# A graph layer on one core: three banks for transposed one-hots, one for sums, and two engines' orders rearranged

## The chip, the cores and the metric

One Trainium2 chip, one of its cores. The metric is the device time of one execution in microseconds (us), as the median of several runs. Lower is better.

## What is computed

The reference, cut to what matters:

```python
x_i, x_j = x[dst], x[src]                       # x: 100000 x 48, 25000 edges, dst sorted
tmp = concatenate([x_i, x_j, edge_attr], axis=1)   # 25000 x 128
h = relu(tmp @ W1 + b1)                         # 128 hidden
msg = h @ W2 + b2                               # 48
out = segment_sum(msg, dst, num_segments=100000)
return layernorm(x + out, axis=-1)              # all in float32
```

## The kernel before

**Tiling.** The 100,000 nodes are cut into blocks of 384 nodes (`BLOCK`), three blocks make a super group ("group" below; `SUPER` is 3), and there are 88 groups (`NS`), the last two smaller. A block's edges are a stretch of at most 128 rows of the sorted edges. An edge table in device memory is filled first: GpSimd gathers x[src] for 196 tiles of 128 edges by indirect DMA (L823), SyncE writes them out with the attributes (L737), and four groups ahead of use it loads each block's 128 rows into `cat` (L762). In front of all that lies a set-up of some 30 us that finds where each block's edges begin.

**One group.** Its steps, each of which takes the group g, are:

- VectorE makes three one-hots (`make_onehot`, L1187), a 128 x 384 matrix of edges by nodes for each block, in bfloat16.
- TensorE transposes them, three transposes a block (`turn_block`, L909), into a PSUM bank, and ScalarE copies each block to `onehot_t` (L983). There are two such banks, so the third block uses the first one's bank.
- TensorE picks x[dst] with them (`fetch_xdst`, L874 and L877, 18 matmuls). It works on the upper halves of x and on bytes of the lower halves, which ScalarE casts beforehand (`cast_bytes`, L1024). ScalarE puts the result into `cat` (`place_xdst`, L1007 and L1008).
- TensorE transposes `cat` (`turn_cat`, L903), ScalarE copies it (`copy_cat`, L971), TensorE multiplies by W1 (`hidden`, L946), ScalarE applies bias and relu (`relu`, L999), TensorE multiplies by W2 (`messages`, L936 and L939), ScalarE copies the messages (`copy_msg`, L978).
- VectorE splits the messages into three bfloat16 parts (`less_high_msg`, L1168, and `less_middle_msg`, L1175, which needs the result of the first), and TensorE sums them by node with the one-hots (`sums`, L892, 27 matmuls) into one of two banks `sum_ps`.
- The layer norm: VectorE totals x (`total_x`, L1145), centres it (`centre`, L1154), adds the sums (`add_sums`, L1162). ScalarE squares (`square`, L1014), VectorE totals the squares (`total_squares`, L1205), ScalarE takes the root (`root`, L1030), VectorE inverts and scales (`invert`, L1213, `scale`, L1221), and SyncE stores pairs of groups (L783). Inputs `xs` are loaded in pairs (L774), once `add_sums` has freed their slots.

**The order of work.** Each engine has an order written by hand, as a list of (lag, step). `walk` goes through rounds t and issues for each entry the step for group t - lag:

```python
for t in range(min(k for k, stage in stages), NS + max(k for k, stage in stages)):
    for k, stage in stages:
        if 0 <= t - k < NS:
            stage(t - k, *divmod(t - k, BODY))
```

So (2, sums) does the sums of the group two behind, and (-1, turn_onehots) the transposes of the next. Every step waits on semaphores for its inputs and for the release of its buffers. The three lists are at L949 (TensorE), L1033 (ScalarE) and L1223 (VectorE). TensorE does the first two blocks of the next group's one-hots ahead of `hidden` and the third behind it (`turn_last_onehot`), where the first block's bank has been copied; ScalarE copies the third at the end of its round. `sums` waits for `msg_split`, counted by `less_middle_msg`, and for `summed`, counted by `add_sums`, of the group two before.

Of the kernel before, what the change touches and what calls it, by code (L numbers as in the profile page):

```python
# [385 lines left out]
def gnn_resnorm_kernel(nc, x, src, dst, edge_attr, W1, b1, W2, b2, out):  # L386
# [69 lines left out]
    with ExitStack() as ctx:  # L456
# [82 lines left out]
        rstd = sb("rstd", [P, SMALL, SUPER * J])  # L539
        onehot_ps = [bank[i][:, :].bitcast(BF16) for i in range(2)]  # L540
        cat_ps, hid_ps, xdst_ps, msg_ps = bank[2], bank[3], bank[4], bank[5]
        sum_ps = bank[6:8]

# [79 lines left out]
        def first_block(g):  # L623
            return FULL if g == NS - 1 else g * SUPER
# [211 lines left out]
        def _(pe):  # L836
# [44 lines left out]
            def sums(g, r, v):  # L881

                n, blocks, jj = shape_of(g)
                ps, t, m = sum_ps[v % SMALL], v % SMALL, slice(0, blocks * D)
                msg_parts = upper_half(msg[:, t, m]), upper_half(msg_rest[:, t, m]), msg_low[:, t, m]
                pe.wait_ge(msg_split, g + 1)
                if g >= SMALL:
                    pe.wait_ge(summed, g - SMALL + 1)
                for k in range(blocks):
                    for j in range(jj):  # L890
                        for i, part in enumerate(msg_parts):
                            last = pe.matmul(ps[0:n, (k * jj + j) * D:(k * jj + j + 1) * D], onehot[:, v, k, j * n:(j + 1) * n],  # L892
                                             part[:, k * D:(k + 1) * D], start=(k == 0 and j == 0 and i == 0),
                                             stop=(k == blocks - 1 and j == jj - 1 and i == PARTS - 1))
                last.then_inc(sum_done, 1)
# [9 lines left out]

            def turn_block(g, v, k):
                n, blocks, jj = shape_of(g)
                for j in range(jj):
                    last = pe.transpose(onehot_ps[k % 2][0:n, j * P:(j + 1) * P], onehot[:, v, k, j * n:(j + 1) * n],  # L909
                                        ident_b[:, :])  # L910
                last.then_inc(onehot_turned, 1)

            def turn_onehots(g, r, v):

                n, blocks, jj = shape_of(g)
                pe.wait_ge(onehot_ready, g + 1)
                if g >= 1:
                    pe.wait_ge(onehot_t_ready, first_block(g))
                for k in range(min(blocks, 2)):
                    turn_block(g, v, k)  # L920

            def turn_last_onehot(g, r, v):

                n, blocks, jj = shape_of(g)
                if blocks == SUPER:
                    pe.wait_ge(onehot_t_ready, first_block(g) + 1)
                    turn_block(g, v, 2)

# [14 lines left out]
            def hidden(g, r, v):  # L943
# [13 lines left out]
        def _(act):  # L957
# [21 lines left out]

            def copy_block(g, v, k):  # L980
                n, blocks, jj = shape_of(g)
                act.wait_ge(onehot_turned, first_block(g) + k + 1)
                act.activation(onehot_t[0:n, v % SMALL, k, 0:jj * P].bitcast(I32), onehot_ps[k % 2][0:n, 0:jj * P].bitcast(I32),  # L983
                               ACT.Copy).then_inc(onehot_t_ready, 1)

            def copy_onehots(g, r, v):
                n, blocks, jj = shape_of(g)
                for k in range(min(blocks, 2)):
                    copy_block(g, v, k)

            def copy_last_onehot(g, r, v):
                n, blocks, jj = shape_of(g)
                if blocks == SUPER:
                    copy_block(g, v, 2)

# [31 lines left out]
            def root(g, r, v):  # L1027
# [13 lines left out]
        def _(dve):  # L1041
# [95 lines left out]
            dve.tensor_scalar(general[:, :], general_f[:, :], 0.5, None, ALU.is_gt).then_inc(general_done, 1)  # L1137
            def sums_of(g, t):
                n, blocks, jj = shape_of(g)
                return sum_ps[t][0:n, 0:blocks * jj * D].rearrange("p (m d) -> p m d", d=D)  # L1140

# [16 lines left out]
            def add_sums(g, r, v):  # L1158

                dve.wait_ge(sum_done, g + 1)  # L1160
                dve.wait_ge(centred, g + 1)
                dve.tensor_tensor(by_node(ys, g, v), sums_of(g, v % SMALL), by_node(ys, g, v), ALU.add).then_inc(summed, 1)  # L1162

# [51 lines left out]
            def scale(g, r, v):  # L1215
# [36 lines left out]
```

## Time and profile before

| | |
|---|---|
| Time, median of 3 runs | 409.97 us (409.09 to 411.42) |
| The profiled execution's own time | 408.79 us |
| Its span, first to last instruction | 406.7 us |
| Busy: VectorE, TensorE, ScalarE, GpSimd | 92%, 86%, 85%, 52% of the span |
| Mean granted TensorE clock | 0.993 of full speed |
| Data moved by DMA | 66.87 MB, 164 GB/s on average |

The profile shows one execution. PE is TensorE's matmuls, PEld its weight loads, DVE is VectorE, ACT is ScalarE, POOL is GpSimd, SPq is SyncE's DMA queue. In a timeline, a row has the start in us from the span's start, the length in us, engine, line, operation, output<-input with shapes, a count where several were merged, and in brackets the engine's idle time before it with what ended it. An engine takes up its next instruction a little before the last one's recorded end, so starts are the better measure of how long an instruction holds its engine.

### The profile page before, as it was taken

How to read it: one execution, taken by the hardware profiler on the slowest of the kernel's cores; microseconds unless marked ns; L12 is line 12 of the kernel's file. 1: busy time of each engine (PE TensorE's matmuls, PEld its weight loads, DVE VectorE, ACT ScalarE, POOL GpSimd, SP SyncE). 2: the span in 40 equal slices, each digit the busy share in tenths (PEclk: the TensorE clock that was granted, in tenths of full speed). 3: DMA queues.
4: the chain of work that ended last, by engine and by line, in shares of the span. 5: the costliest groups of instructions: out<-in, count | busy, mean ns of one | idle time of the engine just before them, and what ended most of it. 6: DMA issues, size and time to landing. Idle time of an engine off the chain costs nothing.

```text
span 406.7 us, 15841 instructions
## 1 busy us (share of the span) xinstructions
PE 351.3 (86%) x5756; PEld 290.0 (71%) x5756; DVE 373.6 (92%) x1030; ACT 345.7 (85%) x967; POOL 211.4 (52%) x210
## 2 busy tenths in 40 slices
PE   3137989999999999999999999999999999999993
PEld 2025778778787777877778787787877778787772
DVE  6805899999999999999999999999999999999996
ACT  1025899999999999999999999999999999999993
POOL 5777777777777777777777777770000000000000
PEclk9999999999999999999999999999999999999997
DMA  6336879799778988988889987997686877856113
GB/s 141 79 61 118 176 139 216 183 192 175 162 180 191 202 173 174 208 200 186 170 184 216 199 161 173 194 226 149 150 173 178 192 159 166 214 139 175 48 46 108
DMA packets 164946, 66.87 MB, mean 164 GB/s; under 512 B 94525, under 2 KB 164866, under 8 KB 164866
## 3 DMA queue, kind: packets, MB, share of 16 engines
q1 hardware_dynamic: 153706, 59.62, 63.4%
q0 software_dynamic: 6272, 4.83, 9.2%
q10 hardware_dynamic: 4888, 1.38, 1.5%
q8 instruction: 47, 0.77, 0.8%
q14 instruction: 33, 0.27, 0.2%
HBM read 38.46 MB, written 27.33 MB: 162 GB/s over the span
## 4 chain that ended last, share of the span: by engine, by line
ACT 35%; DVE 27%; PE 16%; issue 10%; DMA 5%; SPq 3%; POOL 3%; ACTq 0%; DVEq 0%
PE bank L946 11%; ACT x_bytes L1024 10%; ACT cat_t L971 6%; ACT hid_t L999 5%; DVE ys L1221 5%; DVE onehot L1187 4%; ACT onehot_t L983 4%; DVE sq_total L1205 4%; DVE ys L1162 4%; ACT cat L1008 4%; DVE total L1145 3%; POOL rows L823 3%; DVE ys L1154 3%; ACT std L1030 2%; DMA edge_table<-rows 2%
## 5 line engine op out<-in xcount | busy, mean ns | idle before, releaser
L823 POOL DMA_INDIRECT rows<-in_x_dram,src_cols x196 | 208.8, 1065 | 62.1 <-issue 59.5
L983 ACT ACTIVATE onehot_t<-bank 128x192 int32<-128x192 int32 (+1 forms) x261 | 76.7, 331 | 42.6 <-PE bank L909 40.3
L1187 DVE TENSOR_SCALAR onehot<-node_of,cat 128x384 bf16<-128x384 f16 x260 | 94.8, 366 | 16.4 <-DMA cat<-edge_table 16.4
L946 PE MATMUL bank<-cat_t,w 128*128 128x384 f32 (+1 forms) x176 | 80.4, 538 | 22.7 <-ACT cat_t L971 22.5
L909 PEld LDWEIGHTS bank<-ident_b,onehot 128*128 128x128 bf16 (+1 forms) x782 | 58.7, 99 | 48.9 <-issue 30.0
L909 PE MATMUL bank<-ident_b,onehot 128*128 128x128 bf16 (+1 forms) x782 | 73.0, 221 | 16.1 <-DVE onehot L1187 16.0
L1024 ACT ACTIVATE x_bytes<-xs 128x864 bf16<-128x864 uint8 (+1 forms) x88 | 80.2, 912 | 6.5 <-DMA xs<-in_x_dram 6.5
L877 PE MATMUL bank<-x_bytes,onehot_t 128*128 128x96 bf16 (+1 forms) x782 | 76.9, 204 | 0.0
L874 PE MATMUL bank<-xs,onehot_t 128*128 128x48 bf16 (+1 forms) x782 | 74.9, 186 | 1.4
L939 PE MATMUL bank<-w2c,hid_t 128*128 128x48 f32 x522 | 70.8, 271 | 0.0
L892 PE MATMUL bank<-msg,onehot 128*128 128x48 bf16 (+1 forms) x782 | 69.0, 184 | 2.0 <-DVE msg_low L1175 1.8
L892 PE MATMUL bank<-msg_rest,onehot 128*128 128x48 bf16 (+1 forms) x782 | 68.8, 183 | 0.0
L892 PE MATMUL bank<-msg_low,onehot 128*128 128x48 bf16 (+1 forms) x782 | 68.8, 183 | 0.0
L874 PEld LDWEIGHTS bank<-xs,onehot_t 128*128 128x128 bf16 (+1 forms) x782 | 58.1, 96 | 12.2
L939 PEld LDWEIGHTS bank<-w2c,hid_t 128*128 128x128 f32 x522 | 64.9, 191 | 0.0
L892 PEld LDWEIGHTS bank<-msg,onehot 128*128 128x128 bf16 (+1 forms) x782 | 62.5, 96 | 2.6 <-DVE msg_low L1175 2.4
L892 PEld LDWEIGHTS bank<-msg_rest,onehot 128*128 128x128 bf16 (+1 forms) x782 | 61.3, 96 | 0.0
L892 PEld LDWEIGHTS bank<-msg_low,onehot 128*128 128x128 bf16 (+1 forms) x782 | 61.1, 96 | 0.0
L877 PEld LDWEIGHTS bank<-x_bytes,onehot_t 128*128 128x128 bf16 (+1 forms) x782 | 59.0, 97 | 0.3 <-issue 0.2
L1162 DVE TENSOR_TENSOR ys<-bank,ys 128x432 f32<-128x432 f32 (+1 forms) x88 | 52.1, 592 | 5.3 <-PE bank L892 5.1
L1221 DVE TENSOR_TENSOR ys<-ys,rstd 128x432 f32<-128x432 f32 (+1 forms) x88 | 53.0, 602 | 3.0
L946 PEld LDWEIGHTS bank<-cat_t,w 128*128 128x128 f32 x176 | 26.4, 189 | 37.9 <-ACT cat_t L971 37.4
(102 smaller groups left out, 621.8 us busy)
## 6 DMA issues: line engine op xcount, KB each, us to landing
out_dram<-ys SPq DMA_DIRECT2D x43, 432.0 KB
xs<-in_x_dram SPq DMA_DIRECT2D x41, 432.0 KB
cat<-edge_table SPq DMA_DIRECT2D x261, 40.5 KB
edge_table<-rows SPq DMA_DIRECT2D x65, 121.5 KB
rows<-in_x_dram,src_cols POOLq DMA_INDIRECT x196
rows<-in_edge_attr_dram SPq DMA_DIRECT2D x28, 96.0 KB
xs<-in_x_dram ACTq DMA_DIRECT2D x2, 432.0 KB
rows<-in_edge_attr_dram ACTq DMA_DIRECT2D x1, 384.0 KB, 4.9
```

Source lines behind the costliest of these rows:

```text
L823: pool.indirect_dma_start(rows[:, t, 0:D], None, x[:, :], bass.IndirectOffsetOnAxis(ap=src_cols[:, t:t + 1], axis=0)).then_inc(xsrc_in[s], 16)
L874: pe.matmul(xdst_ps[:, k * D:(k + 1) * D], selected, high[:, m * D:(m + 1) * D], start=(k == 0 and j == 0), stop=False)
L877: last = pe.matmul(xdst_ps[:, first:first + D * PIECES], selected, low[:, m * D * PIECES:(m + 1) * D * PIECES], start=False, stop=(k == bl ...
L892: last = pe.matmul(ps[0:n, (k * jj + j) * D:(k * jj + j + 1) * D], onehot[:, v, k, j * n:(j + 1) * n], part[:, k * D:(k + 1) * D], start=( ...
L909: last = pe.transpose(onehot_ps[k % 2][0:n, j * P:(j + 1) * P], onehot[:, v, k, j * n:(j + 1) * n], ident_b[:, :])
L939: last = pe.matmul(msg_ps[:, k * D:(k + 1) * D], hid_t[:, v % SMALL, k * P:(k + 1) * P], w2c[:, :], start=False, stop=(k == blocks - 1))
L946: pe.matmul(hid_ps[:, 0:blocks * P], w1[:, :], cat_t[:, v % SMALL, 0:blocks * P], start=True, stop=True).then_inc(hid_done, 1)
L983: act.activation(onehot_t[0:n, v % SMALL, k, 0:jj * P].bitcast(I32), onehot_ps[k % 2][0:n, 0:jj * P].bitcast(I32), ACT.Copy).then_inc(oneh ...
L1024: act.activation(x_bytes[0:n, g % CAST_SLOTS, 0:m * PIECES].rearrange("p (m c) -> p m c", c=PIECES), low, ACT.Copy).then_inc(x_cast, 1)
L1162: dve.tensor_tensor(by_node(ys, g, v), sums_of(g, v % SMALL), by_node(ys, g, v), ALU.add).then_inc(summed, 1)
L1187: made = dve.tensor_scalar(onehot[:, v, k, 0:n * jj], nodes[:, 0:n * jj], float((first_block(g) + k) * BLOCK), cat[:, v, k, P:P + 1], ALU. ...
L1221: dve.tensor_tensor(y, y, rstd[0:n, t, 0:m].unsqueeze(2).broadcast_to([n, m, D]), ALU.mult).then_inc(normed, 1)
```

## The change

The one-hots' transposes get three banks, so that each block has its own, and the sums get one bank. TensorE transposes all three blocks ahead of `hidden`, and the step behind it is gone. ScalarE copies the three blocks one after the other at the end of its round; `square` goes from the end of the round (lag 2) to the place behind `relu` (lag 3), and `root` from behind `place_xdst` to behind `copy_msg`. In VectorE's round the first two one-hots come first, side by side; `total_squares` stands behind `total_x`, `centre` behind that, then the third one-hot, `add_sums`, `invert`, `scale`, and at the end the two steps that split the messages, one directly behind the other.

```diff
-        onehot_ps = [bank[i][:, :].bitcast(BF16) for i in range(2)]
-        cat_ps, hid_ps, xdst_ps, msg_ps = bank[2], bank[3], bank[4], bank[5]
-        sum_ps = bank[6:8]
+        onehot_ps = [bank[i][:, :].bitcast(BF16) for i in range(SUPER)]
+        cat_ps, hid_ps, xdst_ps, msg_ps, sum_ps = bank[3:8]
...
             def sums(g, r, v):
...
                 pe.wait_ge(msg_split, g + 1)
-                if g >= SMALL:
-                    pe.wait_ge(summed, g - SMALL + 1)
+                if g >= 1:
+                    pe.wait_ge(summed, g)
...
-            def turn_block(g, v, k):
...
             def turn_onehots(g, r, v):
 
                 n, blocks, jj = shape_of(g)
                 pe.wait_ge(onehot_ready, g + 1)
-                if g >= 1:
-                    pe.wait_ge(onehot_t_ready, first_block(g))
-                for k in range(min(blocks, 2)):
-                    turn_block(g, v, k)
-
-            def turn_last_onehot(g, r, v):
-
-                n, blocks, jj = shape_of(g)
-                if blocks == SUPER:
-                    pe.wait_ge(onehot_t_ready, first_block(g) + 1)
-                    turn_block(g, v, 2)
+                for k in range(blocks):
+                    if g >= 1:
+                        pe.wait_ge(onehot_t_ready, min(first_block(g - 1) + k + 1, first_block(g)))
+                    for j in range(jj):
+                        last = pe.transpose(onehot_ps[k][0:n, j * P:(j + 1) * P], onehot[:, v, k, j * n:(j + 1) * n],
+                                            ident_b[:, :])
+                    last.then_inc(onehot_turned, 1)
...
-            walk(((0, fetch_xdst), (2, sums), (1, messages), (0, turn_cat), (-1, turn_onehots), (0, hidden),
-                  (-1, turn_last_onehot)))
+            walk(((0, fetch_xdst), (2, sums), (1, messages), (0, turn_cat), (-1, turn_onehots), (0, hidden)))
...
             def copy_onehots(g, r, v):
...
+                for k in range(blocks):
+                    act.wait_ge(onehot_turned, first_block(g) + k + 1)
+                    act.activation(onehot_t[0:n, v % SMALL, k, 0:jj * P].bitcast(I32), onehot_ps[k][0:n, 0:jj * P].bitcast(I32),
+                                   ACT.Copy).then_inc(onehot_t_ready, 1)
...
-            walk(((1, relu), (0, place_xdst), (3, root), (-1, cast_bytes), (1, copy_msg), (0, copy_cat), (-1, copy_onehots),
-                  (2, square), (-1, copy_last_onehot)))
+            walk(((1, relu), (3, square), (0, place_xdst), (-1, cast_bytes), (1, copy_msg), (3, root), (0, copy_cat),
+                  (-1, copy_onehots)))
...
-            walk(((3, total_squares), (-2, first_onehot), (0, total_x), (2, add_sums), (3, invert), (3, scale),
-                  (-2, second_onehot), (1, less_high_msg), (-2, third_onehot), (1, less_middle_msg), (0, centre)))
+            walk(((-2, first_onehot), (-2, second_onehot), (0, total_x), (3, total_squares), (0, centre), (-2, third_onehot),
+                  (2, add_sums), (3, invert), (3, scale), (1, less_high_msg), (1, less_middle_msg)))
```

## Rows read from the trace of the kernel before

**Rows 1.** The page: the span, and each engine's busy time, share and instructions.
```profile
span 406.7 us, 15841 instructions
PE 351.3 (86%) x5756; PEld 290.0 (71%) x5756; DVE 373.6 (92%) x1030; ACT 345.7 (85%) x967; POOL 211.4 (52%) x210
```

**Rows 2.** Busy time by stretch: start:end, length, each engine's busy time (instructions).
```profile
69.12:271.49 202.37, 189.30 (x3169) 157.03 (x3168) 200.70 (x530) 188.78 (x529) 158.45 (x145) 1.00 0.87 187
271.49:384.76 113.27, 106.20 (x1783) 88.28 (x1782) 108.14 (x299) 105.81 (x298) 2.06 (x3) 1.00 0.70 164
```

**Rows 3.** Timeline of ScalarE, one round from cat_t to cat_t.
```profile
215.52 0.49 ACT L971 ACTIVATE cat_t<-bank 128x384 f32<-128x384 f32 x1
...
216.33 0.57 ACT L1014 ACTIVATE sq<-ys 128x432 f32<-128x432 f32 x1
217.18 0.33 ACT L983 ACTIVATE onehot_t<-bank 128x192 int32<-128x192 int32 x1 [0.28 <-PE bank L909]
217.41 0.58 ACT L999 ACTIVATE hid_t<-bank,b1c 128x384 f32<-128x384 f32 x1
217.98 0.35 ACT L1007 ACTIVATE cat<-bank 128x144 bf16<-128x144 f32 x1
...
219.47 0.29 ACT L978 ACTIVATE msg<-bank 128x144 f32<-128x144 f32 x1
219.72 0.49 ACT L971 ACTIVATE cat_t<-bank 128x384 f32<-128x384 f32 x1
```

**Rows 4.** Timeline of TensorE: the halt inside fetch_xdst, and hidden.
```profile
213.15 0.20 PE L877 MATMUL bank<-x_bytes,onehot_t 128*128 128x96 bf16 x1
213.36 0.20 PE L874 MATMUL bank<-xs,onehot_t 128*128 128x48 bf16 x1
...
216.06 0.91 PE L946 MATMUL bank<-cat_t,w 128*128 128x384 f32 x2 [0.24 <-ACT cat_t L971]
```

**Rows 5.** Timeline of VectorE, one round without gathers.
```profile
334.35 0.60 DVE L1154 SCALAR_TENSOR_TENSOR ys<-total,xs 128x432 f32<-128x432 f32 x1
334.87 0.59 DVE L1205 TENSOR_REDUCE sq_total<-sq 128x9 f32<-128x432 f32 x1
...
335.60 0.60 DVE L1145 TENSOR_REDUCE total<-xs 128x9 f32<-128x432 f32 x1
336.36 0.61 DVE L1162 TENSOR_TENSOR ys<-bank,ys 128x432 f32<-128x432 f32 x1 [0.16 <-PE bank L892]
...
338.55 0.60 DVE L1154 SCALAR_TENSOR_TENSOR ys<-total,xs 128x432 f32<-128x432 f32 x1
```

**Rows 6.** Timelines of VectorE and GpSimd in one group of the stretch with gathers.
```profile
258.09 0.31 DVE L1187 TENSOR_SCALAR onehot<-node_of,cat 128x384 bf16<-128x384 f16 x1
...
258.53 0.53 DVE L1187 TENSOR_SCALAR onehot<-node_of,cat 128x384 bf16<-128x384 f16 x1
...
259.20 0.60 DVE L1154 SCALAR_TENSOR_TENSOR ys<-total,xs 128x432 f32<-128x432 f32 x1
...
260.23 0.46 DVE L1187 TENSOR_SCALAR onehot<-node_of,cat 128x384 bf16<-128x384 f16 x1
...
257.86 1.13 POOL L823 DMA_INDIRECT rows<-in_x_dram,src_cols  x1 [0.31 <-issue]
259.29 1.32 POOL L823 DMA_INDIRECT rows<-in_x_dram,src_cols  x1 [0.30 <-issue]
260.92 0.94 POOL L823 DMA_INDIRECT rows<-in_x_dram,src_cols  x1 [0.30 <-issue]
```

**Rows 7.** Timeline of ScalarE near the end, where no next one-hot follows.
```profile
392.04 0.49 ACT L971 ACTIVATE cat_t<-bank 128x384 f32<-128x384 f32 x1
...
393.53 0.58 ACT L999 ACTIVATE hid_t<-bank,b1c 128x384 f32<-128x384 f32 x1
```

**Rows 8.** Timeline of VectorE near the end: the two steps that split the messages.
```profile
392.26 0.30 DVE L1168 TENSOR_TENSOR msg_rest<-msg 128x144 f32<-128x144 f32 x1
392.60 0.31 DVE L1175 TENSOR_TENSOR msg_low<-msg_rest 128x144 bf16<-128x144 f32 x1
```

More of the change, by code:

```diff
@@ L883, in sums @@
                 n, blocks, jj = shape_of(g)
-                ps, t, m = sum_ps[v % SMALL], v % SMALL, slice(0, blocks * D)
+                t, m = v % SMALL, slice(0, blocks * D)
                 msg_parts = upper_half(msg[:, t, m]), upper_half(msg_rest[:, t, m]), msg_low[:, t, m]
                 pe.wait_ge(msg_split, g + 1)
-                if g >= SMALL:
-                    pe.wait_ge(summed, g - SMALL + 1)
+                if g >= 1:
+                    pe.wait_ge(summed, g)
                 for k in range(blocks):
@@ L891, in sums @@
                         for i, part in enumerate(msg_parts):
-                            last = pe.matmul(ps[0:n, (k * jj + j) * D:(k * jj + j + 1) * D], onehot[:, v, k, j * n:(j + 1) * n],
+                            last = pe.matmul(sum_ps[0:n, (k * jj + j) * D:(k * jj + j + 1) * D], onehot[:, v, k, j * n:(j + 1) * n],
                                              part[:, k * D:(k + 1) * D], start=(k == 0 and j == 0 and i == 0),
@@ L904, in turn_cat @@
                 last.then_inc(cat_turned, 1)
-            def turn_block(g, v, k):
-                n, blocks, jj = shape_of(g)
[L908 to L911, printed above, removed]
             def turn_onehots(g, r, v):
@@ L916, in turn_onehots @@
                 pe.wait_ge(onehot_ready, g + 1)
-                if g >= 1:
-                    pe.wait_ge(onehot_t_ready, first_block(g))
-                for k in range(min(blocks, 2)):
-                    turn_block(g, v, k)
-            def turn_last_onehot(g, r, v):
-                n, blocks, jj = shape_of(g)
-                if blocks == SUPER:
-                    pe.wait_ge(onehot_t_ready, first_block(g) + 1)
-                    turn_block(g, v, 2)
+                for k in range(blocks):
[5 more added lines that the diff above has]
+                    last.then_inc(onehot_turned, 1)
             def messages(g, r, v):
@@ L978, in copy_msg @@
                 act.activation(msg[:, v % SMALL, 0:blocks * D], msg_ps[:, 0:blocks * D], ACT.Copy).then_inc(msg_ready, 1)
[L980 to L984, printed above, removed]
             def copy_onehots(g, r, v):
                 n, blocks, jj = shape_of(g)
[L988 to L994, printed above, removed]
+                for k in range(blocks):
+                    act.wait_ge(onehot_turned, first_block(g) + k + 1)
+                    act.activation(onehot_t[0:n, v % SMALL, k, 0:jj * P].bitcast(I32), onehot_ps[k][0:n, 0:jj * P].bitcast(I32),
+                                   ACT.Copy).then_inc(onehot_t_ready, 1)
             def relu(g, r, v):
@@ L1137, in _, with sums_of @@
             dve.tensor_scalar(general[:, :], general_f[:, :], 0.5, None, ALU.is_gt).then_inc(general_done, 1)
-            def sums_of(g, t):
+            def sums_of(g):
                 n, blocks, jj = shape_of(g)
-                return sum_ps[t][0:n, 0:blocks * jj * D].rearrange("p (m d) -> p m d", d=D)
+                return sum_ps[0:n, 0:blocks * jj * D].rearrange("p (m d) -> p m d", d=D)
             def total_x(g, r, v):
@@ L1161, in add_sums @@
                 dve.wait_ge(centred, g + 1)
-                dve.tensor_tensor(by_node(ys, g, v), sums_of(g, v % SMALL), by_node(ys, g, v), ALU.add).then_inc(summed, 1)
+                dve.tensor_tensor(by_node(ys, g, v), sums_of(g), by_node(ys, g, v), ALU.add).then_inc(summed, 1)
             def less_high_msg(g, r, v):
```

## The prediction

> **What bounds the kernel now.** I read the page first: VectorE is busy 92% of the span, TensorE 86%, ScalarE 85% [rows 1]. Three engines share the bound, so shares decide nothing; the loop that links them has to be found. Next the table of stretches [rows 2]. Each super group costs VectorE and ScalarE 11 instructions, so 530 instructions in the 202.37 us up to 271.49 are 48 groups, 4.216 us each, and 299 in the following 113.27 us are 27 groups, 4.195 us each. GpSimd's gathers run only in the first stretch (145, about 3 a group). VectorE is busy 99% of that stretch and 95% of the second.
>
> The timeline of ScalarE for one group [rows 3] shows the loop. cat_t is copied at 215.52; hidden's matmuls start at 216.06, 0.54 later, and take 0.91 [rows 4]; the last one-hot's transposes stand behind them, so ScalarE sits idle 0.28 us before the third onehot_t copy at 217.18, though it had nothing to do with that group's hidden layer. Only after that copy come relu (217.41), place_xdst (217.98), root, the byte cast, copy_msg (219.47) and the next cat_t (219.72): 4.20 us. Two smaller waits lie inside it. An instruction gives way to the next about 0.11 before its end (0.33 long, next after 0.23), so relu of 0.58 would free the engine after 0.47, but place_xdst starts after 0.57: it waits for fetch_xdst, which itself stood still for the third copy (matmuls at 213.15, then only at 213.36) [rows 4]. And copy_msg of 0.29 would be done in 0.18, but cat_t comes after 0.25: it waits for turn_cat. So 0.10 and 0.07 of waiting, besides the 0.28.
>
> VectorE is near its own bound. Without gathers, its group is 338.55 - 334.35 = 4.20 with one wait: from total_x (335.60) to add_sums (336.36) are 0.76, where such an instruction of 0.60 holds the engine about 0.51 (centre to total_squares, 334.35 to 334.87) [rows 5]. Its own work is 4.20 - 0.25 = 3.95. With gathers there is no such wait, and one-hots of 0.31 last 0.46 to 0.53 [rows 6]: 4.216 - 3.95 = 0.27 a group is interference with GpSimd.
>
> **The change, part by part.**
> (a) All nine transposes stand ahead of hidden, and the three copies directly behind copy_cat. The wait for the last block leaves the loop. What is late next is relu, which now waits for hidden alone. The last groups before the end show that form, as there is no next one-hot there: cat_t starts at 392.04, relu at 393.53, 1.49 us [rows 7], against 217.41 - 215.52 = 1.89 in the loop. Gain 0.40. The three copies (0.39 + 3 x 0.22 = 1.05) fit inside 1.49, with a new idle time of about 0.4 behind them.
> (b) square moves from that shadow to behind relu, into the loop: 0.57 - 0.11 = 0.46 more. But it covers the two small waits, 0.17: fetch starts straight behind hidden and needs no copy any more. Net cost 0.29. root moves behind copy_msg, at no cost to ScalarE (the same instructions in another order). ScalarE's loop becomes 4.20 - 0.40 + 0.29 = 4.09; I take 4.09.
> (c) TensorE. Of its 4.20, 0.17 was the halt inside fetch and goes; 4.03 is the most its loop can be, and the transposes taken from behind hidden now stand in its wait for cat_t (0.24) [rows 4]. It stays under 4.09.
> (d) One sum bank in place of two. sums of a group now waits for add_sums of the group before. In VectorE's new order that add stands ahead of the less_middle for which sums waits anyway (msg_split), so the new wait ends first in every round. Cost 0; upper bound one add less its overlap, 0.51, if the order were otherwise. The Trainium skill (Trainium Kernel Development and Optimization, Best Practices) says to double-buffer for performance, which speaks against this edit. By it a sum and an add that overlapped would come in series; the kernel's own order already puts them in series, so I leave the sum as it is.
> (e) VectorE. The same 11 instructions, but less_middle now follows less_high at once and needs its result. The last rounds show that pair: 392.26 to 392.60, 0.34, where 0.22 is what a 0.31 instruction holds the engine [rows 8]. Plus 0.12: own work 4.07, just under ScalarE's 4.09. Crossing waits: with cat_t at 0, square ends at 1.49 + 0.47 + 0.57 = 2.53, so total_squares starts at 2.57 or later. It stands 0.95 behind the start of VectorE's round (two one-hots, one reduce), so the round starts at 1.62 or later. less_middle, 3.84 + 0.30 behind that start, has to be done when fetch of the next round ends on TensorE, about 1.9 + 4.09: the round has to start by about 1.8. Between 1.62 and 1.8 nobody waits; it fits, narrowly. root's result is then needed later than it is made.
> (f) Interference with the gathers is the unknown cost. A gather left alone lasts 0.94 and the next comes 0.30 later [rows 6]. In the group shown, the gather of 259.29 overlaps centre (259.20 to 259.80, two SBUF inputs) and lasts 1.32; the one-hot of 260.23 lasts 0.15 too long. That is, it was held until about 0.58 after centre's end. In the new order the long two-input instruction ahead of the first one-hot is scale. It ends 0.08 behind less_high's start, so the port is clear at 0.08 + 0.58 = 0.66 behind that start, and the first one-hot wants it at 0.34 + 0.22 = 0.56: it is held 0.10. Laying the other two gathers at 1.25 apart, their ends fall into the reduces, not onto the third one-hot, which today is hit in about half of the groups (0.53). If the gather slips behind less_high instead, the second one-hot is held 0.17. So 0.10, at worst of this pattern 0.17; as an unknown cost its bounds are 0 and today's 0.27. I take 0.10, as the nearest group gives it: VectorE's period with gathers is 4.07 + 0.10 = 4.17, and VectorE, not ScalarE, binds there.
> (g) SyncE's queue: no instruction is added, and its stores and loads wait for normed and summed, which come at the new pace. Transfers are ahead by four groups. Start: fed by transfers up to about 54 us, no change (estimate, plus or minus 0.5). End: root now waits behind copy_msg, so in the last four rounds invert and scale can come up to one root (0.30) later: I take 0.4, bounds 0 and 1.2.
>
> **The sum**: with gathers 48 x (4.17 - 4.216) = -2.2; without 27 x (4.09 - 4.195) = -2.8; end +0.4; in all -4.6 on the profiled execution's 408.79 (its span 406.7 and 2.1 around it). The median of the runs is 409.97, 1.2 above the profiled one; taken from it, 405.4.
>
> **The rivals.**
> A. The gathers don't touch the one-hots, so 4.09 holds throughout. For: two one-hots now lie side by side and could share one encounter; against: the gathers fall into step with VectorE today. 48 x (4.09 - 4.216) = -6.0, with -2.8 and +0.4: 401.6.
> B. The change does not shorten ScalarE's loop: relu's new idle time (about 0.4) takes the place of the old (0.28), and with the square in the loop everything ends at 4.20, or VectorE's narrow window of 0.2 is missed by some tenths in every round. For: the margin is built of differences of 0.1. Time 409.97 + 0.4 = 410.4; as good as no change.
> C. Slower: VectorE binds and keeps all its interference. Its dependent pair adds 0.12, and in the gather stretch the period is 3.95 + 0.12 + 0.27 = 4.34: 48 x 0.124 = +6.0, less 2.8, plus 0.4: 413.6. It turns to a loss where the interference is over 0.20 a group (48 x 0.05 = 2.4). For: VectorE has no wait there that could absorb anything. Against: the third one-hot moves away from the place where it is hit.
> D. Each pair of one-hots is shut out for most of a gather, half of 0.94 on average: 4.07 + 0.47 = 4.54, 48 x 0.32 = +15.6, in all 423. Against: a one-hot of 0.53 lay in the middle of a gather of 1.13 [rows 6], so it was held 0.22, not until the gather's end. The Trainium skill (SBUF — State Buffer, Who interferes with whom) has the shared pair of ports as an exclusive lock for a whole instruction, which would be this rival; the trace doesn't agree, as the two overlap for most of their length.
>
> **How the numbers follow.** The measurement tells about 0.5%, 2.0 us, from no change: faster is under 407.9. My forecast, 0.55; with 0.17 in place of 0.10, or 4.24, it is 408.7, so 0.48 of it is faster and 0.07 the same. A 0.16, faster. B 0.13, the same. C 0.13, 0.12 of it slower, 0.01 the same. D 0.03, slower. Faster 0.64, same 0.21, slower 0.15. The range takes in A with the start's bound below and reaches over B, leaving out most of C and D: 400.5 to 411.0. The forecast's own range is 404 to 409.
>
> **What the profile after would show.** Right: relu waiting about 0.3 to 0.4 us for L946, place_xdst waiting for nothing; behind the last gather a period of 4.09; less_high to less_middle 0.34; with gathers a period near 4.17, VectorE without idle time, the first one-hot above 0.31 and the third at 0.31; no wait of L892 for add_sums. Wrong: a wait of total_squares for square, or of sums for msg_low (B); one-hots longer in sum than 0.31 x 3 + 0.20 (C); a period that is the same in both stretches (A).

## The result, and the profile after

| | before | changed |
|---|---|---|
| Median of 20 runs each | 410.21 us (408.09 to 412.20) | 408.10 us (404.78 to 416.84) |
| Profiled execution | 408.79 us | 409.69 us |
| Its span | 406.7 us | 407.7 us |

The ratio of the changed kernel to the one before is 0.9937, with a 95% interval of 0.9913 to 0.996: 0.6% faster, where 1.1% was forecast (405.4 of 409.97). The executions of the changed kernel lie much further apart, and the one that was profiled is not one of its quick ones. So the question is not only what was won, but what takes it away again in some executions. (The ratios here leave out executions over 1.5% above the fastest of the same kernel: in this measurement four of the changed kernel's twenty, 412.3 to 416.8 us, and none of the kernel before; the medians of all twenty give 0.995.) By the prediction's own threshold of 407.9 us, 408.10 falls just outside "faster" and into "the same".

The first view to read is the timeline of ScalarE for one round, the counterpart of [rows 3] and [rows 7]. Line numbers from here on are those of the kernel that is named; the tiles' names tell the step.

```profile
333.07 0.51 ACT L958 ACTIVATE cat_t<-bank 128x384 f32<-128x384 f32 x1
333.44 0.80 ACT L972 ACTIVATE onehot_t<-bank 128x192 int32<-128x192 int32 x3
334.58 0.58 ACT L978 ACTIVATE hid_t<-bank,b1c 128x384 f32<-128x384 f32 x1 [0.34 <-PE bank L934]
335.06 0.55 ACT L993 ACTIVATE sq<-ys 128x432 f32<-128x432 f32 x1
335.52 0.33 ACT L986 ACTIVATE cat<-bank 128x144 bf16<-128x144 f32 x1
...
336.79 0.30 ACT L965 ACTIVATE msg<-bank 128x144 f32<-128x144 f32 x1
336.96 0.32 ACT L1009 ACTIVATE std<-sq_total,eps 128x9 f32<-128x9 f32 x1
337.15 0.51 ACT L958 ACTIVATE cat_t<-bank 128x384 f32<-128x384 f32 x1
```

From cat_t to relu are 1.51 us, from cat_t to cat_t 4.08. relu waits 0.34 for hidden, and place_xdst (L986) waits for nothing, 0.46 behind the square. That is the round that the forecast had built (1.49 and 4.09).

The timeline of VectorE, in the stretch with gathers, with the end of one round and the head of the next, and GpSimd's gather at that place (counterpart of [rows 6] and [rows 8]):

```profile
199.96 0.64 DVE L1166 TENSOR_SCALAR onehot<-node_of,cat 128x384 bf16<-128x384 f16 x2
...
202.06 0.31 DVE L1166 TENSOR_SCALAR onehot<-node_of,cat 128x384 bf16<-128x384 f16 x1
...
203.56 0.30 DVE L1147 TENSOR_TENSOR msg_rest<-msg 128x144 f32<-128x144 f32 x1
203.90 0.31 DVE L1154 TENSOR_TENSOR msg_low<-msg_rest 128x144 bf16<-128x144 f32 x1
204.12 0.65 DVE L1166 TENSOR_SCALAR onehot<-node_of,cat 128x384 bf16<-128x384 f16 x2
...
203.26 1.21 POOL L822 DMA_INDIRECT rows<-in_x_dram,src_cols  x1 [0.30 <-issue]
```

The pair of one-hots lasts 0.64 or 0.65, the third 0.31, and less_middle comes 0.34 behind less_high. The round is 204.12 - 199.96 = 4.16. Without gathers, the same pair:

```profile
334.91 0.54 DVE L1166 TENSOR_SCALAR onehot<-node_of,cat 128x384 bf16<-128x384 f16 x2
335.37 0.59 DVE L1124 TENSOR_REDUCE total<-xs 128x9 f32<-128x432 f32 x1
335.88 0.59 DVE L1184 TENSOR_REDUCE sq_total<-sq 128x9 f32<-128x432 f32 x1
337.11 0.61 DVE L1133 SCALAR_TENSOR_TENSOR ys<-total,xs 128x432 f32<-128x432 f32 x1 [0.64 <-DMA out_dram<-ys]
```

0.54 against 0.64: the interference is 0.10, once a round. The last of these rows is the surprise. centre (L1133) sits idle for a transfer: the store that has to free its slot of `ys`. The starts of L1133 through the whole trace are 4.16 to 4.18 apart with gathers and 4.06 to 4.08 without, but for a few rounds: 5.46, 5.54, 4.77, 5.26, 4.79 and 4.31. Those six are longer by 1.29 + 1.37 + 0.60 + 1.09 + 0.72 + 0.24 = 5.3 us together. That is nearly all that the shorter rounds had won: 48 x (4.17 - 4.216) = -2.2 and 26 x (4.07 - 4.199) = -3.4.

The waits of VectorE between 60 and 390 us, then those of SyncE's queue between 60 and 375 us, where the last edge loads and x loads are issued, each with the sum in us, the number and the longest:

```profile
DVE ys L1133 <- DMA out_dram<-ys: 4.7, 5, 1.3
DVE sq_total L1184 <- ACT sq L993: 0.3, 1, 0.3
```

```profile
SPq L758 <- DMA edge_table<-rows: 40.5, 20, 3.5
SPq L773 <- DVE ys L1141: 2.4, 7, 0.5
SPq L782 <- DVE ys L1200: 1.8, 4, 0.5
```

SyncE waits for transfers at L758 (the landing of its edge-table writes, ahead of the edge loads) and for VectorE at L782 (the store) and L773 (the x load). Only the waits for VectorE are slack, time in which SyncE is ahead of the engines: 1.8 + 2.4 = 4.2 us over 315 us. (Behind 375 us it waits longer, up to 7.6 us at once, but there only the last stores are left to issue, and no load stands behind them.) The same waits in the kernel before, whose lines are L774 and L783, make 6.3 us:

```profile
SPq L774 <- DVE ys L1162: 4.0, 5, 1.7
SPq L783 <- DVE ys L1221: 2.3, 6, 0.6
```

SyncE's timeline in the changed kernel, ahead of the stalled centre:

```profile
327.98 1.40 SPq L761 DMA_DIRECT2D cat<-edge_table  x3
329.44 0.42 SPq L773 DMA_DIRECT2D xs<-in_x_dram  x1
329.91 0.54 SPq L782 DMA_DIRECT2D out_dram<-ys  x1
330.69 1.99 SPq L761 DMA_DIRECT2D cat<-edge_table  x3
```

The store leaves the queue directly behind the x load at 329.91, and centre starts at 337.11, 7.2 us later. In the kernel before, centre stood at the end of the round, some 2.4 us later in it.

### The profile page after: what moved, and what is told of

Same layout as the page of the kernel before. It is cut to its first block, busy times and chain, and to the rows that moved or that the text cites. A ratio compares the mean times of both kernels' runs of the same rounds, so it can differ in the third digit from the quotient of the medians.

```text
span 407.7 us, 15842 instructions
## 1 busy us (share of the span) xinstructions
PE 349.8 (86%) x5756; PEld 290.0 (71%) x5756; DVE 371.4 (91%) x1030; ACT 334.5 (82%) x967; POOL 210.1 (52%) x210
## 4 chain that ended last, share of the span: by engine, by line
DVE 49%; issue 14%; DMA 10%; SPq 10%; ACT 8%; PE 5%; POOL 3%; DVEq 0%; ACTq 0%
DVE onehot L1166 11%; DVE ys L1200 9%; DVE ys L1133 8%; DVE ys L1141 7%; DMA out_dram<-ys 7%; DVE total L1124 6%; SPq L761 5%; DVE msg_rest L1147 3%; PE bank L934 3%; POOL rows L822 3%; ACT x_bytes L1003 2%; DVE rstd L1192 2%; SPq L743 2%; ACT hid_t L978 2%; DVE sq_total L1184 1%
## 5 line engine op out<-in xcount | busy, mean ns | idle before, releaser
L1166 DVE TENSOR_SCALAR onehot<-node_of,cat 128x384 bf16<-128x384 f16 x260 | 79.7, 334 | 14.8 <-DMA cat<-edge_table 14.7
L891 PE MATMUL bank<-msg,onehot 128*128 128x48 bf16 (+1 forms) x782 | 70.3, 185 | 15.1 <-DVE msg_low L1154 8.2
L972 ACT ACTIVATE onehot_t<-bank 128x192 int32<-128x192 int32 (+1 forms) x261 | 68.1, 347 | 17.6 <-PE bank L913 17.6
L891 PEld LDWEIGHTS bank<-msg,onehot 128*128 128x128 bf16 (+1 forms) x782 | 60.7, 96 | 24.3 <-DVE msg_low L1154 22.2
L978 ACT ACTIVATE hid_t<-bank,b1c 128x384 f32<-128x384 f32 (+1 forms) x88 | 50.8, 577 | 31.7 <-PE bank L934 31.7
L913 PE MATMUL bank<-ident_b,onehot 128*128 128x128 bf16 (+1 forms) x782 | 58.9, 221 | 15.9 <-DVE onehot L1166 15.9
L876 PEld LDWEIGHTS bank<-x_bytes,onehot_t 128*128 128x128 bf16 (+1 forms) x782 | 56.4, 97 | 19.7 <-issue 19.6
L891 PE MATMUL bank<-msg_rest,onehot 128*128 128x48 bf16 (+1 forms) x782 | 69.1, 183 | 0.4 <-issue 0.4
L891 PE MATMUL bank<-msg_low,onehot 128*128 128x48 bf16 (+1 forms) x782 | 69.1, 183 | 0.0
L876 PE MATMUL bank<-x_bytes,onehot_t 128*128 128x96 bf16 (+1 forms) x782 | 65.6, 204 | 0.0
L913 PEld LDWEIGHTS bank<-ident_b,onehot 128*128 128x128 bf16 (+1 forms) x782 | 51.7, 99 | 17.7 <-issue 10.7
L873 PE MATMUL bank<-xs,onehot_t 128*128 128x48 bf16 (+1 forms) x782 | 64.1, 185 | 0.0
L891 PEld LDWEIGHTS bank<-msg_rest,onehot 128*128 128x128 bf16 (+1 forms) x782 | 61.5, 96 | 0.7 <-issue 0.7
L891 PEld LDWEIGHTS bank<-msg_low,onehot 128*128 128x128 bf16 (+1 forms) x782 | 61.1, 96 | 0.5 <-issue 0.5
L1133 DVE SCALAR_TENSOR_TENSOR ys<-total,xs 128x432 f32<-128x432 f32 (+1 forms) x88 | 51.9, 590 | 4.8 <-DMA out_dram<-ys 4.7
```

The costliest lines, as they stand in the source:

```text
L873: pe.matmul(xdst_ps[:, k * D:(k + 1) * D], selected, high[:, m * D:(m + 1) * D], start=(k == 0 and j == 0), stop=False)
L876: last = pe.matmul(xdst_ps[:, first:first + D * PIECES], selected, low[:, m * D * PIECES:(m + 1) * D * PIECES], start=False, stop=(k == bl ...
L891: last = pe.matmul(sum_ps[0:n, (k * jj + j) * D:(k * jj + j + 1) * D], onehot[:, v, k, j * n:(j + 1) * n], part[:, k * D:(k + 1) * D], sta ...
L913: last = pe.transpose(onehot_ps[k][0:n, j * P:(j + 1) * P], onehot[:, v, k, j * n:(j + 1) * n], ident_b[:, :])
L1133: dve.scalar_tensor_tensor(out=by_node(ys, g, v), in0=total[0:n, v, 0:m].unsqueeze(2).broadcast_to([n, m, D]), scalar=-1.0 / D, in1=by_nod ...
L1166: made = dve.tensor_scalar(onehot[:, v, k, 0:n * jj], nodes[:, 0:n * jj], float((first_block(g) + k) * BLOCK), cat[:, v, k, P:P + 1], ALU. ...
```

## The experiments

Twelve kernels ran, in three sets of four (experiments 1 to 4; 5, 7, 8 and 9; 6 and 10 to 12), the kernels of a set on one chip with runs of the kernel before. Two theories for the lost time stood against each other at first. Q: centre is the victim of a store that is issued too late for its new place. R: transfers are slow at random, and the place of the store has no part in it.

**1. The store one round earlier.**

```diff
-STORE = 4
+STORE = 3
```

> The changed kernel with stores issued one round earlier in SyncE's queue (lag 5 in place of 6). Theory Q (the changed kernel loses time where centre, now 2.4 us earlier in VectorE's round, waits for the store that frees its slot of ys, and the store stands behind the x load and the waits for edge-table writes in SyncE's queue): centre's waits for out_dram<-ys go from 4.7 us to 0, rounds of 4.17 with gathers and 4.07 without stay, 403 to 404 us, and runs lie within 1% of each other. Rival R (the transfers themselves are slow at random, wherever the store stands): waits for transfers of about 5 us remain on some engine, 407 to 409 us, spread as in the changed kernel.

Ratio 0.9848 (0.9808 to 0.9887), median 405.98 us, runs from 404.94 to 407.58. All rounds from the ninth group on are 4.17 (48 groups, 4.169 on average) and 4.07 (26 groups, 4.068). The busy times of these stretches, counterpart of [rows 2] (start:end, length, busy time of PE, PEld, DVE, ACT, POOL with instructions, granted clock, DMA share, GB/s):

```profile
69.84:269.95 200.11, 188.90 (x3171) 156.92 (x3171) 196.81 (x529) 183.64 (x529) 156.21 (x145) 1.00 0.87 188
274.12:379.89 105.77, 100.50 (x1718) 84.78 (x1717) 103.98 (x287) 96.85 (x287) 0.00 (x0) 1.00 0.69 163
```

No engine waits for a transfer any more. R falls: the same transfers, in another order, disturb nothing. The time of 403 to 404 us that was expected did not come: the quickest execution took 404.94. In the profiled one, of 407.58, the rounds start some 3 us later than in the changed kernel's first profile (see "The start" below).

**2. centre at the end of VectorE's round,** with the store as in the changed kernel.

```diff
-            walk(((-2, first_onehot), (-2, second_onehot), (0, total_x), (3, total_squares), (0, centre), (-2, third_onehot),
-                  (2, add_sums), (3, invert), (3, scale), (1, less_high_msg), (1, less_middle_msg)))
+            walk(((-2, first_onehot), (-2, second_onehot), (0, total_x), (3, total_squares), (-2, third_onehot),
+                  (2, add_sums), (3, invert), (3, scale), (1, less_high_msg), (1, less_middle_msg), (0, centre)))
```

> The changed kernel with centre back at the end of VectorE's round, store order as it was. Theory Q: centre has 2.4 us more of slack, its waits for out_dram<-ys vanish or fall under 1 us in sum; the interference of the gathers may differ by 0.05 a round, 403 to 406 us. Rival R: the waits stay, 407 to 409 us.

Ratio 1.0008 (0.9978 to 1.0038). centre no longer waits, but the time is not won back, which neither theory had said. VectorE's waits show where it went:

```profile
DVE onehot L1166 <- DMA cat<-edge_table: 5.0, 10, 1.1
```

The edges' rows for the first one-hot come too late instead. Up to 375 us SyncE does not wait for an engine once: its slack is 0, and its queue is now the bound for parts of the run. Q in its narrow form, a store too late for centre, is not enough. The queue as a whole is late.

Where nothing stalls, the rounds of this kernel are 4.07 to 4.08 with gathers too, as in all but one of the 36 rounds from 62 to 210 us. The pair of one-hots, with centre directly ahead of it, is mostly not held up at all:

```profile
161.11 0.60 DVE L1133 SCALAR_TENSOR_TENSOR ys<-total,xs 128x432 f32<-128x432 f32 x1
161.63 0.54 DVE L1166 TENSOR_SCALAR onehot<-node_of,cat 128x384 bf16<-128x384 f16 x2
```

So the place of centre takes the 0.10 of interference away, with the two steps that split the messages still side by side. That matters for experiment 8.

**3. The store one round later,** `STORE = 5`.

> The changed kernel with stores one round later (lag 7). Theory Q: nearly every pair of groups now waits in centre for its store, 0.2 to 1 us a pair at least, so 415 to 440 us. Rival R: no systematic wait, 408 to 411 us.

Ratio 0.9838 (0.9787 to 0.989), median 405.78 us, and the same rounds of 4.17 and 4.07 as in experiment 1. Q fell here: a store issued later than in the changed kernel is as good as one issued earlier. What both have in common is an odd lag: SyncE issues the x load in even rounds, and the store then falls into the odd ones.

**4. The kernel before with the store one round later.**

> The kernel before with stores one round later (lag 7). Theory Q: its centre stands at the end of the round and has room, so 410 to 413 us, with a few waits of centre. Rival R: the same 410 us without waits of centre.

Ratio 0.9956 (0.9921 to 0.9991), median 410.52 us, no waits for transfers in its profile and rounds of 4.09, 4.20 and 4.31 as before. In this set the kernel before ran at a median of 413.2 us against 410.2 in the first measurement; it, too, may be disturbed at times by transfers. Beside experiment 3 this is the fairest measure of the change itself: both kernels with the store at lag 7, in one set, 405.78 against 410.52 us, 1.2% less.

This led to theory B: a load and a store issued in the same round are too much at once, and the edge-table write and the edge loads behind them are late.

**5. The x load moved to the odd rounds, the store as in the changed kernel.**

```diff
-X_AHEAD = 4
+X_AHEAD = 3
```

> The changed kernel with its store where it was (lag 6) and the x load one round later (three groups ahead in place of four), so that load and store are issued in different rounds. Theory B (what costs is that a load and a store of 864 KB each are issued one behind the other in the same round of SyncE, so that the edge-table write behind them lands late and holds SyncE's queue): no wait of centre, rounds 4.17 and 4.07, 405 to 406 us against about 413 of the kernel before on a chip like the last one, ratio 0.98 to 0.99. Theory E (what costs is that the store is issued too late for centre): store as late as in the changed kernel, so centre waits as there, ratio 0.993 or above.

Ratio 0.9843 (0.9801 to 0.9885), median 406.17 us, rounds 4.169 and 4.068. The store is where it was, and the gain is that of experiment 1. (The profile gives each of these transfers 432 KB, not the 864 that the expectation says.)

**6. Store ahead of the x load, in the same round.**

```diff
-                     (-X_AHEAD, load_nodes), (STORE + PAIR, store))
+                     (STORE + PAIR, store), (-X_AHEAD, load_nodes))
```

> The changed kernel with the store issued directly ahead of the x load in the same round. If what counts is that both are issued together, so that the edge-table write and the edge loads behind them are late: stalls stay, 406.5 to 410 us. If what counts is only that the store stands behind the load and so lands late for centre: no wait of centre, 405 to 406 us.

Ratio 0.9867 (0.9844 to 0.9891), median 405.45 us, no wait of centre, rounds 4.169 and 4.066. So B fell in its strict form as well: a load and a store in one round do no harm, if the store comes first. Its waits in SyncE's queue, again up to 375 us:

```profile
SPq L758 <- DMA edge_table<-rows: 29.1, 15, 3.1
SPq L773 <- DVE ys L1141: 13.1, 13, 2.9
SPq L782 <- DVE ys L1200: 5.8, 8, 1.7
```

The slack is 13.1 + 5.8 = 18.9 us in place of 4.2. Here is the same count for every profile. The column of the edge loads' issues sums their rows in SyncE's timeline between 60 and 390 us, 228 loads or nearly so in each; the last column goes to 390 us as well:

| Kernel | Lag and place of the store | Edge loads' issues, us | SyncE's slack up to 375 us, us | Engines' waits for transfers, us |
|---|---|---|---|---|
| before | 6, behind the x load | 148 | 6.3 | 0 |
| before (7) | 5, alone | 116 | 22.9 | 0 |
| before (4) | 7, alone | 116 | 33.3 | 0 |
| before, VectorE's new order (10) | 5, alone | 120 | 24.7 | 0 |
| changed | 6, behind the x load | 145 | 4.2 | 4.7 |
| changed, again (11) | 6, behind the x load | 144 | 3.7 | 0.3 |
| changed, centre last (2) | 6, behind the x load | 145 | 0 | 5.0 |
| changed, centre between (12) | 6, behind the x load | 144 | 1.5 | 9.3 |
| changed (6) | 6, ahead of the x load | 130 | 18.9 | 0 |
| changed, x load in odd rounds (5) | 6, alone | 128 | 16.8 | 0 |
| changed (1) | 5, alone | 119 | 20.4 | 0 |
| changed (3) | 7, alone | 120 | 25.9 | 0 |
| changed, centre between (8) | 5, alone | 119 | 13.3 | 0 |
| changed, VectorE's old order (9) | 5, alone | 116 | 16.9 | 0 |

Where the store stands directly behind the x load, SyncE needs 14 to 32 us more to issue the same edge loads and has at most 6.3 us of slack; with rounds of 4.07 to 4.17 in place of 4.20 most of that is used up, and some engine waits for a transfer. The slack tells which kernels are exposed, not how much one execution loses: the two profiles of the changed kernel have 4.2 and 3.7 us of slack, and 4.7 and 0.3 us of waits.

The extra issue time has a place. In the changed kernel the three edge loads directly behind the pair of x load and store take 2.2 us on average (36 times), the three of the other rounds 1.6; in the kernel before it is 2.2 and 1.7. With the store ahead of the x load both are 1.7, and with the store alone all average 1.5 to 1.7.

**7. The kernel before with the store at lag 5.**

> The kernel before with its store one round earlier (lag 5). Theory B: its rounds of 4.20 leave SyncE's queue about 11 us of slack over the loop, so no wait goes; ratio 0.995 to 1.002. Rival (the separate rounds help whatever kernel): 0.985 to 0.99.

Ratio 0.9932 (0.99 to 0.9964). Its profile has the rounds of before (4.231 on average with gathers; without, 4.180 on average and 4.20 singly, but for a catch-up behind the last gather). The expectation of no change missed: in this set (median of before 412.9 us) the order of the queue is worth 0.7% to the kernel before as well. No execution of the kernel before that stalls was profiled. (The 11 us of slack in the expectation count a wait at the end of the run; up to 375 us they are 6.3.)

**8. centre between the two steps that split the messages,** with lag 5.

```diff
-STORE = 4
+STORE = 3
...
-            walk(((-2, first_onehot), (-2, second_onehot), (0, total_x), (3, total_squares), (0, centre), (-2, third_onehot),
-                  (2, add_sums), (3, invert), (3, scale), (1, less_high_msg), (1, less_middle_msg)))
+            walk(((-2, first_onehot), (-2, second_onehot), (0, total_x), (3, total_squares), (-2, third_onehot),
+                  (2, add_sums), (3, invert), (3, scale), (1, less_high_msg), (0, centre), (1, less_middle_msg)))
```

> The changed kernel with lag 5 for the store and centre between less_high and less_middle, where it covers the 0.12 that less_middle waits. Theory: without gathers VectorE's own work falls to 3.95 and ScalarE's loop holds the round, 4.07 to 4.09, no gain; with gathers, if VectorE's 4.07 + 0.10 is the bound, the round falls to 4.08 to 4.12: 2.5 to 4 us less than 405.9. Rival (ScalarE or TensorE hold 4.17 too): 4.17 stays. Or centre, now directly ahead of the first one-hots, raises the interference to 0.15 to 0.37, and the round is 4.10 to 4.30.

Ratio 0.9758 (0.9715 to 0.9801), median 402.41 us: the fastest of all. Both stretches have rounds of 4.076 on average:

```profile
68.67:264.34 195.67, 186.95 (x3169) 156.91 (x3168) 192.78 (x529) 179.28 (x528) 151.77 (x144) 1.00 0.89 192
268.43:374.41 105.98, 101.08 (x1717) 85.00 (x1716) 104.13 (x287) 97.07 (x287) 1.28 (x1) 1.00 0.73 168
```

VectorE's gap of 0.12 behind less_high is filled, and the loop of ScalarE and TensorE holds the round. As only VectorE's order differs from experiment 1 here, this shows that in the changed kernel VectorE was the bound of the stretch with gathers; experiments 8 and 9 together, with two orders of VectorE and 4.08 without gathers in both, show that 4.08 is the round of ScalarE and TensorE.

It does not show that filling the gap is what wins. Two things changed at once: the gap is filled, and centre now stands close ahead of the first one-hots. Experiment 2 has the second alone, with the gap open, and its undisturbed rounds with gathers are 4.08 as well. On average over the stretch with gathers, the pair of one-hots takes 0.64 us in experiment 1, 0.55 in experiment 2 and 0.57 here, where 0.54 is the pair without gathers. So the interference is mostly gone before the gap comes into it. What the filled gap adds is room: some pairs here still take 0.76,

```profile
199.79 0.76 DVE L1166 TENSOR_SCALAR onehot<-node_of,cat 128x384 bf16<-128x384 f16 x2
```

and rounds of 4.16 are made up by rounds of 3.99 behind them. Centre last with the store at lag 5 was not run; it would tell what the gap alone is worth.

**9. VectorE's old order in the changed kernel,** with lag 5 (the walk of before at VectorE, all else changed).

> The changed kernel with lag 5 for the store and VectorE's order of before. The bank and ScalarE's part alone then. Theory: VectorE's own work is 3.95, but its interference is that of before, so rounds of 4.10 to 4.31 with gathers (mean 4.21) and 4.08 to 4.12 without: 406 to 408.5 us, ratio 0.99 to 0.995. Rival (the old order does not fit ScalarE's, as total_squares waits for a square that now comes 0.5 later in the round): waits of total_squares for square, rounds over 4.15 without gathers.

Ratio 0.9895 (0.9846 to 0.9945). Rounds of 4.09 and 4.31 with gathers, 4.231 on average; 4.078 without. total_squares doesn't wait for square.

**10. VectorE's new order in the kernel before,** with lag 5.

> The kernel before (two banks for one-hots, ScalarE's old order) with VectorE's new order and the store at lag 5. Theory: the new order needs the square early in ScalarE's round and the root late; with ScalarE's old order root waits for total_squares, which now starts 0.95 into VectorE's round instead of at its start. Rounds over 4.25 also without gathers, waits of root for total_squares, 411 to 430 us. Rival (the order of VectorE alone already brings the gain by less interference): rounds of 4.20 throughout, 408 to 409 us.

Ratio 1.0012 (0.9983 to 1.0041). Rounds of 4.20 in both stretches, 4.201 and 4.197; root doesn't wait. My theory for this run fell. Of the rival, the rounds of 4.20 came, but not its 408 to 409 us: the median is 410.66 us, so VectorE's order alone brings no gain. The round of ScalarE absorbs the new order. ScalarE's wait is the old one:

```profile
ACT onehot_t L983 <- PE bank L909: 22.0, 79, 0.3
```

**11. The changed kernel again,** in the third set.

> The changed kernel as it is, beside the others of this call on one chip. Theory B (load and store of a pair issued in the same round of SyncE cost it the transfers' stalls): 407 to 409 us or more, ratio 0.988 to 0.996, and stalls at other rounds than in its first profile.

Ratio 0.9982 (0.995 to 1.0013), median 410.15 us beside 410.43. The ratio is just above the interval that was expected, so in this set nothing is left of the gain. Its profiled execution, with a span of 406.1 us, has only short extra waits (rounds of 4.41, 4.15 and 4.17 in place of 4.07), but its rounds start 2.7 us later than those of the first profile. Beside experiment 6, in the same set, the swap of store and x load alone is worth 410.15 against 405.45 us.

**12. centre between, but the store at lag 6.**

> The changed kernel with centre between less_high and less_middle, and the store as in the changed kernel (lag 6). Theory B: at rounds of 4.08 SyncE's queue has still less slack, so transfers stall some engine (the first one-hot for its edges, as with centre last) for 3 to 8 us in sum: 404.5 to 410 us against 402.4 with lag 5. Rival (lag 5 matters only for the early centre): 402 to 403 us.

Ratio 0.9948 (0.9916 to 0.998), median 409.98 us, 405.55 to 415.62. With the same VectorE order as the fastest kernel, and the place of the store as the only difference, the ratio to the kernel before is 2% worse; the two ran in different sets, so the size is less sure than the direction. Its waits for transfers:

```profile
DVE onehot L1166 <- DMA cat<-edge_table: 7.1, 9, 1.7
DVE ys L1133 <- DMA out_dram<-ys: 2.2, 4, 1.0
```

and those of its queue, up to 375 us:

```profile
SPq L758 <- DMA edge_table<-rows: 37.3, 18, 3.7
SPq L773 <- DVE ys L1141: 1.0, 2, 0.5
SPq L782 <- DVE ys L1200: 0.5, 2, 0.3
```

## Why the prediction came out as it did

The sum of the loops held. The term that failed is (g), SyncE's queue, which was put at nothing. That the median still came out at 408.1, inside the forecast's own range of 404 to 409, owes something to luck: the two profiles of the changed kernel have stalls of 4.7 and 0.3 us, and its executions run from 404.8 to 416.8.

- (a), (b) **ScalarE's loop**: 4.09 forecast, 4.08 measured; relu waits 0.34, place_xdst for nothing. Experiment 9 has this part with VectorE's old order: 4.078 without gathers.
- (c), (d) **TensorE and the single sum bank**: no wait of `sums` for `add_sums` shows in any profile of these kernels. What does show is a wait of `sums` for msg_low, which the prediction had named as a sign of rival B. In experiment 1 it is `PEld bank L891 <- DVE msg_low L1154: 12.6, 50, 0.3`, and 46 of the 50 lie in the stretch with gathers. It is not B, as ScalarE's loop did shorten: where VectorE's round is 4.17 and TensorE's work shorter, TensorE waits for VectorE's last step once a round.
- (e) **VectorE's dependent pair**: 0.34 as forecast, own work 4.07. Experiment 8 takes the pair apart and wins 0.09 a round with gathers (4.169 to 4.076), but experiment 2 has the same 4.08 with the pair left together, so the 0.09 can't be put down to it.
- (f) **The gathers**: 0.10 taken, 0.10 measured (0.64 against 0.54), on the first pair, and the third one-hot is at 0.31. The period of 4.17 held in 48 rounds of experiment 1. The place is the predicted one too: the gather of 203.26 meets scale, lasts 1.21 and ends at 204.47, 0.35 behind the start of the first pair of one-hots. The Trainium skill (SBUF — State Buffer, Who interferes with whom) lets the later one wait until the other has finished. The traces agree with that in one half only. All 72 one-hots of the kernel before that last longer than 0.36 us between 70 and 265 us end 0.07 to 0.10 us behind the end of a gather; so does the one of 258.53 in [rows 6], at 259.06 against 258.99, which the prediction read as not held until the gather's end. But 46 others, which start 0.2 to 0.4 us into a gather, take 0.31 or 0.32, as they do without one, and end 0.6 us before it does. What costs is being caught at a gather's end, and that is what makes the loss small. When one is caught the rows don't say: 21 more end 0.1 to 0.2 us ahead of a gather's end and lose nothing.
- **Which part brings what**, by experiments 1, 9 and 10:

| Rounds, us | with gathers | without |
|---|---|---|
| VectorE's old order, old rest (before) | 4.216 | 4.199 |
| VectorE's new order, old rest (10) | 4.201 | 4.197 |
| VectorE's old order, new rest (9) | 4.231 | 4.078 |
| all new, lag 5 (1) | 4.169 | 4.068 |
| all new, centre between, lag 5 (8) | 4.076 | 4.076 |

The banks with ScalarE's order alone win only where no gathers run; VectorE's order alone wins nearly nothing; both are needed with gathers.

- (g) **SyncE's queue**: taken at 0 because no instruction was added and transfers are "ahead by four groups". Measured: 5.3 us in the profiled execution. Two things were left out. centre was moved 2.4 us forward, and I asked only what waits for it, not what it waits for, `y_out`, a store. And I never counted the queue's own slack, though the trace of before had it: 6.3 us in 315, of which the shorter rounds take away 5.6 us, so that a late landing here and there reaches the engines. The gain is 0.6% in the first measurement, nothing in the third set, and 1.3 to 1.6% as soon as the store or the load is moved (experiments 1, 3, 5, 6); of that, 0.4% in the first set and 0.7% in the second came to the kernel before as well, by the same edit of the store (experiments 4 and 7). With the queue's part taken out on both sides (experiments 3 and 4), 1.2% is left, beside a forecast of 1.1%: the rounds were forecast well, and the cost of the queue was not there.
- **The start**, forecast as no change, plus or minus 0.5: less_high of the ninth group starts at 72.7 us in the kernel before and at 73.0 in the changed kernel's first profile, but at 75.8 in its second (experiment 11) and at 76.0 and 76.2 in experiments 1 and 3. This is more than the bound. It makes up 3 us of the 407.58 of experiment 1's profiled execution. Profiles with the same engine orders lie on both sides (73.7 and 73.8 in experiments 6 and 5), so whether the change has a part in it is open.
- **The end**: 0.4 forecast. From the start of the last full less_high (395.90 before, 395.79 changed) to the last instruction of VectorE are 8.3 us before and 9.0 changed, so 0.7. It is not only root that comes late, as forecast: total_squares now waits for square, 0.2 to 0.5 us in each of the last rounds.

Of the rivals, none was what happened. A had the right idea for another kernel: with centre last or between, gathers that hardly touch the one-hots and the same round in both stretches are what experiments 2 and 8 show. C's reasoning (VectorE has nothing to absorb a delay with) is right, but its interference did not stay.

**What stays open.** Why SyncE issues the edge loads more slowly when the store stands behind the x load (144 to 148 us against 116 to 130 for the same loads) was not tried apart. The x load's own waits for VectorE, 2.4 us in all in the changed kernel, are too short for it; the transfers that then run at the same time as the edge loads might be it. The table and the averages show that it goes with the place of the store, no more. The kernel before was profiled only in a quick execution (408.79 us), so what its executions of up to 418 us in the first two sets wait for is not known; nor why the changed kernel's cost differs between the sets.

## What to carry to other kernels

When a step is moved forward in its engine's order, list all that it waits for, the release of its own output's slot too, and follow each back into the DMA queue that serves it. When a change shortens a round, count the slack of every queue that is paced by it, in its own waits for the engines and without the end of the run: here a queue with 2% of slack (6.3 us in 315) let transfers stall the engines once rounds were 1 to 3% shorter. Where a queue holds a load and a store of the same size, try the store first, or in another round, before touching the engines; here that was one constant, worth 0.4 to 0.7% to the kernel before, and without it the change brought 0.6% or nothing in place of 1.2%. And when a variant wins, look for an older run that has only one of its two differences, as experiment 2 has of experiment 8.

## What the runs showed of the hardware

- A wait for a transfer moves from one instruction to another and stays as long: 4.7 us at centre, 5.0 us at the first one-hot when centre was put last.
- Three edge loads (L761) take 1.4 to 2.0 us to issue in the rows above. Over the run, the same loads cost 116 to 148 us of the queue, with the order of two other transfers.
- GpSimd's gathers and VectorE's one-hots fall into step. With the old order, one-hots are 0.31, 0.47 or 0.53 in a changing pattern and rounds are mostly 4.09 or 4.31; with the new one, every undisturbed round is 4.17; with centre close ahead of the first one-hots, 4.08.
- A one-hot that a gather lengthens ends 0.07 to 0.10 us behind that gather's end (72 of 72 in the kernel before); one that ends well before it keeps its 0.31 us.
